# Bursts of four in the GpSimd row scatters and row fetches of a four-layer attention and mixture kernel

## The edit

After every four of its indirect DMAs GpSimd now waits for all that it has sent so far to land, before it sends more. This holds for the 64 scatters of the first mixture (the count starts anew at the second half, with no wait between the halves), for the first half's 32 fetches, and for the 2 x 16 scatters of the last mixture. The second half's fetches and the last mixture's output scatters are as before. No transfer, size or order is changed.

```diff
+BURST = 4
 ...
         def fetch(pool, r, c, part):
 ...
             for m in part:
+                if c < NC // 2 and m == BURST:
+                    pool.wait_ge(s_ga[r][s], (k * nt + m) * 16)
+                if c < NC // 2 and m == 0 and c:
+                    pool.wait_ge(s_ga[r][1 - s], (c + 1) // 2 * nt * 16)
                 nc.gpsimd.indirect_dma_start(fetched[:, at + m, :], None, ...)
 ...
         def moe_gpsimd(pool, r):
 ...
             for t in range(NT):
                 for m in range(CHOICES[0]):
                     at = t * CHOICES[0] + m
+                    sent = at % (CHOICES[0] * HT)
+                    if sent and sent % BURST == 0:
+                        pool.wait_ge(s_sc[0][t // HT], sent * 16)
                     nc.gpsimd.indirect_dma_start(sorted_x, ...)
 ...
         def scatter_rows(pool, h, tiles):
 ...
             for t in tiles:
                 k = h * HT + t
+                if t and t % BURST == 0:
+                    pool.wait_ge(s_sc[1][h], t * 16)
                 row = rows_low[:, k, :] if k < LOW * CH else rows_high[:, k - LOW * CH, :]
                 nc.gpsimd.indirect_dma_start(sorted_z[h], ...)
```

## The computation

```python
def _L0_ffn_ref(x, gate_w, W1, b1, W2, b2, sW1, sb1, sW2, sb2):
    x_flat = x.reshape(-1, H)
    probs = jax.nn.softmax(x_flat @ gate_w.T)
    top_w, sel = jax.lax.top_k(probs, 2)
    top_w = top_w / jnp.sum(top_w, axis=-1, keepdims=True)
    combine = jnp.sum(jax.nn.one_hot(sel, E) * top_w[..., None], axis=1)
    h = jax.nn.gelu(jnp.einsum('th,ehf->tef', x_flat, W1) + b1[None], approximate=False)
    y = jnp.einsum('tef,efh->teh', h, W2) + b2[None]
    out = jnp.einsum('teh,te->th', y, combine)
    sh = jax.nn.gelu(x_flat @ sW1 + sb1, approximate=False)
    return (out + sh @ sW2 + sb2).reshape(B, S, H)

def _L3_ffn_ref(x, switch_w, switch_b, w1, b1, w2, b2):
    route_prob = jax.nn.softmax(t @ switch_w + switch_b, axis=-1)
    routes = jnp.argmax(route_prob, axis=-1)
    for e in range(8):
        y = jax.nn.gelu(t @ w1[e] + b1[e]) @ w2[e] + b2[e]
        out = jnp.where((routes == e)[:, None], y, out)
    return (out * jnp.max(route_prob, axis=-1)[:, None]).reshape(b, s, d)

# x is 16 x 256 x 128; for each layer k of four:
x = x + jnp.tanh(g_xattn[k]) * attention_k(_layernorm(x), ctx_1024)
x = x + jnp.tanh(g_ffn[k]) * feed_forward_k(_layernorm(x))
```

## Baseline

| what | value |
|---|---|
| median of 3 runs | 1182.9 us |
| profiled execution, its own time / its span | 1185.32 us / 1183.5 us |
| PE, PEld, DVE, ACT, POOL busy | 80%, 64%, 62%, 56%, 52% |
| TensorE clock over the span | 0.91 of full speed |
| scatters of the first mixture (L1469) | 64, first start 217.5 us, last 297.7 us |
| fetches (L1444) | 64, of which the first half's 32 start at 411.3 to 450.2 us |
| scatters of the last mixture (L1482) | 32, first start 987.7 us, last 1073.6 us |

### One profiled run, no edit

One profiled execution on the slowest core, in us unless ns is written; L12 is line 12 of the kernel. 1 busy time (PEld: TensorE's weight loads), 2 busy tenths in 40 slices (PEclk: granted clock), 3 DMA queues, 4 the chain that ended last, 5 costly groups with the idle time before them and its releaser, 6 DMA issues. The chain is left out here.

```text
span 1183.5 us, 22116 instructions
## 1 busy us (share of the span) xinstructions
PE 941.9 (80%) x7691; PEld 757.9 (64%) x7691; DVE 734.9 (62%) x1613; ACT 661.7 (56%) x1581; POOL 619.9 (52%) x697
## 2 busy tenths in 40 slices
PE   3799998913699925878789899999999986574884
PEld 2577776611599925865567676777777764474884
DVE  6899983500455603859999796565456678252653
ACT  2677775200266603657868886665666564343763
POOL 0477774577600071058878777445545566425443
PEclk9899999955799966989999999999999998586999
DMA  8950000021012221101000000000500000203000
GB/s 253 314 150 1 1 2 1 32 69 53 7 46 73 75 71 46 52 25 32 21 12 2 1 1 1 1 1 2 161 2 1 1 1 17 74 19 89 31 30 27
DMA packets 62288, 53.30 MB, mean 45 GB/s; under 512 B 7491, under 2 KB 54979, under 8 KB 61988
## 3 DMA queue, kind: packets, MB, share of 16 engines
q1 hardware_dynamic: 55588, 38.33, 11.1%
q0 software_dynamic: 6592, 13.58, 3.7%
HBM read 33.14 MB, written 21.99 MB: 47 GB/s over the span
## 5 line engine op out<-in xcount | busy, mean ns | idle before, releaser
L2203 POOL TENSOR_TENSOR ring<-ring,mx 128x1024 f32<-128x1024 f32 x85 | 162.1, 1913 | 100.9 <-DVE mx L2079 100.7
L1277 ACT ACTIVATE pT<-psS,b1copy 128x128 f32<-128x128 f32 x468 | 133.5, 372 | 120.9 <-PE psS L1220 73.8
L1955 ACT ACTIVATE pT<-psT 128x512 f32<-128x512 f32 x192 | 114.6, 597 | 130.1 <-PE psT L1805 122.1
L1805 PE MATMUL psT<-ident,ring 128*128 128x128 f32 x768 | 125.1, 287 | 25.5 <-DVE ring L2084 8.0
L1220 PE MATMUL psS<-ring 128*128 128x128 f32 x936 | 133.0, 288 | 11.3 <-DVE ring L1345 9.9
L1805 PEld LDWEIGHTS psT<-ident,ring 128*128 128x128 f32 x768 | 86.2, 144 | 72.9 <-issue 42.9
L1220 PEld LDWEIGHTS psS<-ring 128*128 128x128 f32 x936 | 121.9, 203 | 13.0 <-DVE ring L1345 9.8
L1444 POOL DMA_INDIRECT xrows<-sorted_y,rows x64 | 67.3, 1051 | 111.3 <-DMA sorted_y<-pT 93.4
L1342 DVE COPY ring<-w 128x512 f32 x117 | 50.0, 427 | 119.4 <-remote 68.8
L2071 DVE TENSOR_TENSOR ring<-psS,bias 128x1024 f32<-128x1024 f32 x96 | 112.7, 1215 | 10.4 <-PE psS L1794 8.7
L2079 DVE TENSOR_REDUCE mx<-ring 128x16 f32<-128x1024 f32 x96 | 112.2, 1209 | 0.0
(11 more groups left out here) (323 smaller groups left out, 2296.9 us busy)
## 6 DMA issues: line engine op xcount, KB each, us to landing
w<-w_dram SPq DMA_DIRECT2D x34, 256.0 KB, 6.0
sorted_x<-late SPq DMA_DIRECT2D x18, 256.0 KB, 3.7
ring<-sorted_x SPq DMA_DIRECT2D x18, 256.0 KB
sorted_y<-pT SPq DMA_DIRECT2D x17, 256.0 KB, 2.4
sorted_z<-blank_dram SPq DMA_DIRECT2D x2, 1584.0 KB, 10.2
x<-sorted_z SPq DMA_DIRECT2D x5, 264.0 KB, 4.2
xnT<-sorted_z SPq DMA_DIRECT2D x5, 264.0 KB
ctxz<-ctxz_dram SPq DMA_DIRECT2D x1, 1056.0 KB, 5.5
```

Source lines behind the costliest of these rows:

```text
L1277: op = nc.scalar.activation(hs[:, j % 2, f, :], psS[:, j % 2, f * P:(f + 1) * P], func, bias=b1copy[:, j % 4, f:f + 1])
L1805: mm = nc.tensor.transpose(psT[:, i * P:(i + 1) * P], ring[:, u % NS, p * P:(p + 1) * P], ident[:])
L1955: nc.scalar.activation(pT[:, u % 2, 4 * h:4 * h + 4, :].rearrange("p a q -> p (a q)"), psT[:, :], ACT.Exp).then_inc(s_pT, 1)
L2203: nc.gpsimd.tensor_tensor(rows_, rows_, mx[:, u % 4, 0:NH].rearrange("p h -> p h ()").broadcast_to([P, NH, SK]), ALU.subtract).then_inc(s_ ...
```

## A guess before measuring

The prediction took the engines' stall during GpSimd's long unbroken sending as the bound: at most 51 us, fetches 36 less about 6, last mixture at most 8, together 89; three quarters, 67 us, gave about 1116 us, range 1082 to 1165 us.

## Measured

Faster: a run takes 5.6% less time than it did.

| kernel | median | ratio to before, 95% interval |
|---|---|---|
| before, beside it | 1183.56 us | |
| changed | 1118.67 us (4 runs, 1114.04 to 1121.98) | 0.944 (0.942 to 0.947) |

The change takes 64.9 us off. The profiled execution took 1121.25 us, its span 1119.5 us.

The account below looks back on a forecast made before the run.

Parts of the forecast that it names:

- The other engines nearly stop after some 13 sends, with a data path that isn't full; bursts keep the backlog short.: Scatters and fetches: something fills up and drains slowly, about 8 us past the scatters, at DMA share 0.15 to 0.20.
- The shared expert is done at 260 us, the first load comes at about 269 us, the experts start near 275 us.: First mixture: 145 matmuls left after 234 us take 26 us; seven waits of about 1.4 us delay the load from 259.59 us.
- At most 51 us gained from it.: First mixture: experts start near 275 us instead of 326 us, counted as at most 51 us off the time.
- The fetches give back 36 us, less 6 us for late combines.: First half's fetches: at most 36 of 38 us come back, less about 6 us as slower fetching holds up the last combines.
- At most 8 us in the last mixture.: Last mixture: waits in its scatters expected to gain at most 8 us net.
- A quarter of the 89 us that the terms add up to is lost, because the backlog partly builds up again in pauses of 1.4 us.: Whole sum: 1.4 us pauses after 5 us of sending are short against an 8 us drain, so three quarters, 67 us, taken.
- The rival: All 27 waits: engines slowed whenever GpSimd sends, so waits stretch the stall to about 1220 us; slower by over 0.5%: 0.11.

## Looking back

### Why the prediction came out right, and where its steps missed

The main cause is shown: the pause between bursts takes away a stall of all engines that unbroken sending by GpSimd brings about. With an addition of 1.05 us on GpSimd in place of every wait for landing the kernel took 1116.3 us, against 1118.7 us with the waits; with a bound of eight scatters under way, which was never reached, and no pause it took 1186.1 us, as before (1185.8 us beside it). The forecast was 1116 us in a range of 1082 to 1165 us, and 1118.7 us was measured. That the sum came so close is in part luck: what two of its terms had too high is about what was taken off for another reason.

- *The other engines nearly stop after some 13 sends, with a data path that isn't full; bursts keep the backlog short.* Right. TensorE did 146 matmuls in the 26 us in which it had done 30, and the granted clock there rose from 0.62 to 0.97 of 2.4 GHz, with the same transfers (17 of them sent in those 26 us instead of 22).
- *The shared expert is done at 260 us, the first load comes at about 269 us, the experts start near 275 us.* Right: 257, 271.8 and 274.8 us. Of the seven new waits before that load six cost 1.24 us over the usual gap of 0.30 us and the first 2.93 us, 10.4 us in all where 9.8 us had been reckoned; a slow send and a start 1 us later make up the rest.
- *At most 51 us gained from it.* This step missed: 51.3 us are gained at the start of the experts, but 13.8 us are given back before the fetches begin. The prediction left out of the sum there what GpSimd still has to do. In the kernel before it sent the second half's 32 scatters and prepared the attention's masks while the engines had nothing but the shared expert left to do; now it does both beside the experts. TensorE did 330 matmuls in the 48 us with the scatters and 405 in the 52 us after; the kernel before, by its 298 in the first 37 us of the experts and 433 in the next 48 us, needs some 40 and 45 us for as many, so about 7 us are lost in each. With the waits in the first mixture's scatters alone the kernel gained 36.9 us, not 51. That the scatters cost the first 7 us is argued from the overlap and was not tried alone; of the second 7 us the trace accounts for 4.7 us, told below.
- *The fetches give back 36 us, less 6 us for late combines.* Right in its size: that stretch went from 105.9 to 78.4 us, 27.5 us less; that late combines are what is missing from the 36 us is not shown. In the kernel whose first mixture scattered in bursts of sixteen, with no gain there, the fetches' waits were worth 26.1 us.
- *At most 8 us in the last mixture.* This step missed: it took 197.1 us instead of 195.8 us. TensorE did 123 matmuls instead of 52 in 18 us of the second half's scatters, but GpSimd went straight on with the output scatters, which the change leaves unbroken, and there TensorE waited 12.4 us at one stretch. With an addition of 1.05 us after every four output scatters the kernel took 1102.5 us, 16 us less than the changed one.
- *A quarter of the 89 us that the terms add up to is lost, because the backlog partly builds up again in pauses of 1.4 us.* Right in its size, wrong in its reason. With bursts of four nothing built up again before the experts began: the shared expert ran at full pace. The fear was sound for longer bursts: with bursts of sixteen the experts began at 325 us, no earlier than before. What in fact took the quarter are the two steps above, 14 us beside the experts and 9 us in the last mixture (8 us hoped for, 1.3 us lost).
- *The rival: engines are slowed as long as GpSimd sends, and waits only stretch that, to 1220 us.* Ruled out by the shared expert's pace under bursts of four, 146 matmuls in 26 us.

The 4.7 us are two waits of TensorE for VectorE's copies of weights, both while GpSimd adds up the masks. The longer one, 2.64 us (timeline of the kernel after):

```profile
338.60 2.52 POOL L1431 TENSOR_TENSOR bias<-xrows,pen 128x1024 f32<-128x1024 f32 x1
338.84 2.30 DVE L1344 COPY b1copy<-b 128x4 f32 x1
341.66 2.08 PE L1221 MATMUL psS<-ring 128*128 128x128 f32 x8 [2.64 <-DVE ring L1346]
```

A copy of 128x4 that else takes 0.16 us took 2.30 us beside an addition of 2.52 us on GpSimd, and the copy that TensorE needed came after it. In the kernel before the masks were done by 326 us, when the experts began.

VectorE's copies and GpSimd's sends do meet too, in a small way that neither side of the prediction used. In the kernel after, one send of the first mixture's scatters took 1.54 us instead of 0.96 us, and VectorE had begun a copy of 128x1024 of 0.69 us right with it (timeline):

```profile
241.15 1.54 POOL L1477 DMA_INDIRECT sorted_x<-xrows,rows  x1 [0.30 <-issue]
241.16 0.69 DVE L1544 COPY ctxz<-ctxz 128x1024 f32<-128x1024 f32 x1
```

The Trainium skill, "SBUF — State Buffer", box on VectorE blocking DMA under "SBUF: two separate sides", says that GpSimd can't write descriptors while VectorE does a copy between two tiles in SBUF in its two-port mode, and is held up until the copy ends. The trace agrees for this send, 0.58 us longer beside a copy of 0.69 us, but a copy need not hold a send up: the send at 312.35 us kept its 0.96 us, with a copy of 128x512 of 0.42 us wholly within it. The stall that this change removes is another one: while it lasted the sends kept their pace (31 in 40 us), VectorE did nothing in those 40 us, and it was TensorE that stood.

### What to carry to other kernels

When several engines slow down together with work ready and the DMA share low, look at what GpSimd is sending: a long unbroken row of indirect DMAs can cost the others more than the sends themselves. Break the row by about a microsecond after every few sends, by a wait or by other work; what counted here was the pause and the shortness of the burst (four helped, sixteen did not); a bound of eight on what is under way was never reached and changed nothing. And follow the gain to the next unbroken row, here the output scatters, where the same stall is waiting.

### What the runs showed of the hardware

The build-up is not in the transfers. In the kernel before, all had landed 1.43 us after the last of 64 scatters, while TensorE took until 307.7 us to run freely again, nine microseconds after that scatter. While stalled, TensorE issued single instructions whose starts lie on a grid of 0.70 us (matmuls at 281.82, 284.62, 288.12 and 290.22 us in the kernel before: 2.80, 3.50 and 2.10 us apart). What is shared and fills up the profile doesn't show, and it stays open. Each run's span and granted clock come from the profiler's records, so it isn't shown either whether the recording has a part in the stall. Whether the same pause spread evenly over the sends would do as well was not tried.
